# Last layer: every chunk's expert rows loaded plainly by SyncE and added by VectorE, instead of adding transfers from GpSimd

## The chip, the cores and the metric

The kernel runs on one core of one Trainium2 chip. The metric is the device time of one execution in microseconds (us); lower is better. Five engines run their own instruction lists and meet only at semaphores: TensorE (PE), VectorE (DVE), ScalarE (ACT), GpSimd (POOL) and SyncE (SP), which here only issues transfers.

## The reference

Two transformer layers run over 8 x 512 tokens of 128 features. Layer 0 is attention plus a mixture of 8 experts, of which each token uses two. Layer 1 attends over the 16 heads of one token and has a feed-forward part with blockwise 4-bit rounding:

```python
xn = _layernorm(x)
x = x + attention0(xn) + experts0(xn)      # experts0: sum of two experts' rows per token
xn = _layernorm(x)                         # layer 1 starts from the finished sum
q, kv = xn @ Wq + bq, (xn @ Wdown + bdown) @ Wup + bup      # 16 heads of 8
att = softmax(einsum('bthd,btgd->bthg', q, k) / sqrt(8))    # heads of one token against each other
out = einsum('bthg,btgd->bthd', att, v) @ Wout + bout
h = silu(fp4(xn) @ fp4(w_gate).T) * (fp4(xn) @ fp4(w_up).T)
x = x + out + fp4(h) @ fp4(w_down).T
```

`fp4` scales every 16 values by a sixth of their largest magnitude and rounds to a 4-bit grid. The rotation by position in layer 1 is the same for all heads of a token and drops out of the scores.

## The kernel before, in words

The program has three parts: a preparation and layer 0's attention (to about 530 us of the span), the experts (to about 796 us), and layer 1, the last layer (from there to the end, 1112.4 us). The experts write one weighted row per token and chosen expert to `ytok` in HBM, so each token has two rows there, k = 0 and k = 1. Layer 1 has to add both to `x_tok`, which stays in SBUF as 128 partitions x 32 tiles x 128 features (one tile is 128 tokens).

Layer 1 works on 16 pairs j of two tiles each; two pairs are one chunk c of 512 tokens, so there are 8 chunks. Each engine runs a loop over steps s, and in step s it does its piece of pair s - lag, with `pairs(s, lag)`. The order of the calls in that loop is the engine's order of work; nothing else schedules it. Once per chunk, at even s = 2c, VectorE runs `moments(c)`: the rows of the chunk must be complete, and `bn_stats` and `bn_aggr` give mean and variance. GpSimd turns these into scales (`scales`), ScalarE normalises, and the pairs of the chunk go through the pipeline in the next steps.

The pieces that this document speaks of, in the order in which VectorE does them in one step, by their tiles: `mx` and `sc` (`shift_scores`: largest score, then the subtraction), `x_scale` (the scale of the 4-bit blocks), `ht` (`h_shifted`), in even steps `moments`, `prod` (`qk_products`, seven eighths of the products of q and k), `o` (`pv_sum` k = 0), then the feed-forward pieces, `den`, and `o` again (`pv_sum` k = 1). ScalarE makes the exponentials `ex` from `sc`. GpSimd's order in a step is: `pv` (k = 0, the products of `ex` and the values, 128 x 2048), its eighth of `prod` (two instructions), `pv` (k = 1), `xu` and `xq`, in even steps `scales` (`ve`, `rstd`, `nmean`, `nmr`), `hu`, `hq`, and `on`. TensorE sums `prod` into scores (`add_products`, L1786), which `mx` waits for.

How the experts' rows come in before: chunk 0 by one plain transfer of SyncE into `y0`, and two adds of VectorE. Every other chunk comes by two transfers that GpSimd issues (`rows_in`, L1451, k = 0 at step 2c - 4 and k = 1 at step 2c - 2), which add in flight onto `x_tok`; the second waits for the first. GpSimd issues them ahead of its `pv` of that step. VectorE's `moments` then only waits for the second transfer.

Of the kernel before, what the change touches and what calls it, by code (L numbers as in the profile page):

```python
# [7 lines left out]
ACT, ALU, AX = mybir.ActivationFunctionType, mybir.AluOpType, mybir.AxisListType  # L8

B, T, F, H, D = 8, 512, 128, 16, 8  # L10
P = 128
TT = T // P
# [57 lines left out]
def build(nc, a, out):  # L70
# [33 lines left out]
    with ctx:  # L104
        def sb(name, shape, dt=FP32, stack=ctx):
            return stack.enter_context(nc.sbuf_tensor(name, shape, dt))
# [23 lines left out]
        def dram(name, shape, dt):  # L130
            return nc.dram_tensor(name, shape, dt, kind="Internal").ap()


        x_tok = sb("x_tok", [P, NT, F])
# [10 lines left out]
        ytok = dram("ytok", [2 * TOK + NS * CH + 1, F], FP32)  # L145
# [879 lines left out]
        class Layer1Constants:  # L1025

            def __init__(self, st, sem):
                def t(name, shape, dt=FP32):
                    return sb(f"{name}_c", shape, dt, st)

                self.wqkv = t("wqkv", [P, 3 * F])
                self.wdT, self.up, self.bd1 = t("wdT", [LAT, P]), t("up", [LAT + 1, 2 * F]), t("bd1", [LAT + 1, 1])
                self.bias32 = t("bias32", [1, 4 * F])
                self.brest, self.bpart = t("brest", [1, 2, 4 * F]), t("bpart", [1, 3, 4 * F], BF16)
                self.bias3, self.ones3 = t("bias3", [3, 4 * F], BF16), t("ones3", [3, P], BF16)
                self.wo, self.col, self.half_neg = t("wo", [P, F]), t("col", [P, 2]), t("half_neg", [P, TT])
                self.hq, self.y0 = t("hq", [P, 2, 2, 3 * P]), t("y0", [P, TT, 2, F])
                self.s_aw, self.s_fr = sem("attention_weights_loaded"), sem("frames_set")
                self.s_wp, self.s_wb, self.s_bs, self.s_b3 = (sem("weight_products"), sem("weight_product_ready"), sem("bias_step"),
                                                              sem("bias_rows_loaded"))  # L1040
# [316 lines left out]
        def layer1(st, sem, WT, first):  # L1357
            def t(name, shape, dt=FP32):
                return sb(f"{name}_1", shape, dt, st)
# [9 lines left out]
            wqkv, bias3, ones3, wo, col, half_neg, hq = first.wqkv, first.bias3, first.ones3, first.wo, first.col, first.half_neg, first.hq  # L1369
# [23 lines left out]
            hoT = t("hoT", [P, 2, 4, P])  # L1393
            oS = t("oS", [P, 2, 2, F])

            s_y0, s_x0 = sem("first_y_rows_loaded"), sem("first_rows_added")
            s_xa, s_st, s_mv, s_ps, s_rs, s_xn = [[sem(f"rows_added{p}_{k}") for k in range(2)] for p in range(2)], sem("stats_ready"), sem("moments_ready"), sem("pool_step"), sem("scales_ready"), sem("xn_ready")
            s_xp = sem("xn_in_psum")
            s_xb, s_xv, s_xs, s_xS, s_xt, s_xu, s_xq = (sem("x_step"), sem("x_scaled"), sem("x_shift_step"), sem("x_shift_ready"), sem("x_shifted"),
                                                        sem("x_rounded"), sem("x_quantised"))  # L1400
# [13 lines left out]
            def pairs(s, lag):  # L1414
                return [s - lag] if 0 <= s - lag < NP else []

            def chunks(s):
                return [s // 2] if s % 2 == 0 and 0 <= s // 2 < B else []
# [2 lines left out]
            h_psum = ps[:, U:U + 2, 0:I]  # L1421

            def layer1_sync(sp):
                sp.dma_start(first.y0[:, :, :, :], ytok[0:2 * T, :].rearrange("(i p k) f -> p i k f", p=P, k=2)).then_inc(s_y0, 16)
                for j in range(NP):
                    c, i = j // 2, 2 * (j % 2)
                    sp.wait_ge(s_oe, 2 * (j + 1))
                    sp.dma_start(out[c].rearrange("(i p) f -> p i f", p=P)[:, i:i + 2, :], oS[:, j % 2, :, :]).then_inc(s_out[j % 2], 16)
                for p in range(2):
                    sp.wait_ge(s_out[p], 16 * NP // 2)  # L1430

            def layer1_gpsimd(pool):
# [3 lines left out]
                def scales(c):  # L1436
# [5 lines left out]
                    link(nc.gpsimd.tensor_tensor(rstd[:, at], ve[:, :], half_neg[:, :], ALU.pow))  # L1442
                    link(nc.gpsimd.tensor_scalar(nmean[:, :], mv[:, at, 0], -1.0, None, ALU.mult))
                    nc.gpsimd.tensor_tensor(nmr[:, at], nmean[:, :], rstd[:, at], ALU.mult).then_inc(s_rs, 1)

                def rows_in(c, k):
                    if c == 0:
                        return
                    if k == 1:
                        pool.wait_ge(s_xa[c % 2][0], 16 * ((c + 1) // 2))  # L1450
                    nc.gpsimd.dma_start(x_tok[:, c * TT:(c + 1) * TT, :],  # L1451
                                        ytok[2 * T * c:2 * T * (c + 1), :].rearrange("(i p k) f -> p i k f", p=P, k=2)[:, :, k, :],
                                        accum_op=ALU.add).then_inc(s_xa[c % 2][k], 16)

                def x_back(j):
                    pool.wait_ge(s_xt, j + 1)
                    if j >= 1:
                        pool.wait_ge(s_xq, j)
                    nc.gpsimd.tensor_tensor(xu[:, :], xt[:, j % 2, :], xS[:, j % 2, :], ALU.subtract).then_inc(s_xu, 1)  # L1459
                    pool.wait_ge(s_xu, j + 1)  # L1460
                    if j >= 2:
                        pool.wait_ge(s_tr, j - 1)
                    nc.gpsimd.tensor_tensor(xq[:, j % 2, :, :].rearrange("p i (k c) -> p (i k) c", c=BLK),
                                            xu[:, :].rearrange("p (k c) -> p k c", c=BLK),
                                            xsc[:, j % 2, :].unsqueeze(2).to_broadcast([P, 2 * NBX, BLK]), ALU.mult).then_inc(s_xq, 1)

                def qk_products(j):
                    for k in range(2):
                        pool.wait_ge(s_qe, 2 * j + k + 1)
                        if j >= 2:  # L1470
                            pool.wait_ge(s_qs, j - 1)
                        head_product(nc.gpsimd, prod[:, j % 2, k, :], qkv[:, j % 2, k, 0:F], qkv[:, j % 2, k, F:2 * F], DV, D).then_inc(s_qmp, 1)

                def pv_product(j, k):
                    pool.wait_ge(s_ex, j + 1)
                    if j >= 1:
                        pool.wait_ge(s_pvr[k], j)
                    nc.gpsimd.tensor_tensor(pv[:, k, :].rearrange("p (h d g) -> p h d g", d=D, g=H),  # L1478
                                            ex[:, j % 2, k, :].rearrange("p (h g) -> p h g", g=H).unsqueeze(2).to_broadcast([P, H, D, H]),
                                            qkv[:, j % 2, k, 2 * F:3 * F].rearrange("p (d g) -> p d g", g=H).unsqueeze(1).to_broadcast([P, H, D, H]),  # L1480
                                            ALU.mult).then_inc(s_pv[k], 1)
# [21 lines left out]
                                            ALU.mult).then_inc(s_hq, 1)  # L1503

                for s in range(FIRST, LAST):
                    for c in chunks(s + 4):
                        rows_in(c, 0)
                    for c in chunks(s + 2):
                        rows_in(c, 1)
                    for j in pairs(s, 4):  # L1510
                        pv_product(j, 0)
                    for j in pairs(s, 3):
                        qk_products(j)
                    for j in pairs(s, 4):
                        pv_product(j, 1)
                    for j in pairs(s, 2):
                        x_back(j)
                    for c in chunks(s):
                        scales(c)
                    for j in pairs(s, 4):  # L1520
                        h_back(j)
                        head_output(j)

            def layer1_vector(dve):
# [1 line left out]
                hlink = Chain(dve, s_hb)  # L1526

                def moments(c):
                    if c == 0:
                        dve.wait_ge(s_y0, 16)  # L1530
                        for k in range(2):
                            if k == 1:
                                dve.wait_ge(s_x0, 1)
                            nc.vector.tensor_tensor(x_tok[:, 0:TT, :], x_tok[:, 0:TT, :], first.y0[:, :, k, :], ALU.add).then_inc(s_x0, 1)
                        dve.wait_ge(s_x0, 2)
                    else:
                        dve.wait_ge(s_xa[c % 2][1], 16 * ((c + 1) // 2))
                    for r in range(c * TT, (c + 1) * TT):
                        nc.vector.bn_stats(stats[:, r, :], x_tok[:, r, :]).then_inc(s_st, 1)
                    for r in range(c * TT, (c + 1) * TT):  # L1540
                        dve.wait_ge(s_st, r + 1)
                        nc.vector.bn_aggr(mv[:, r, :], stats[:, r, :]).then_inc(s_mv, 1)
# [298 lines left out]
        with stage() as (st, sem):  # L1841
            first = Layer1Constants(st, sem)
# [79 lines left out]
```

## Time and profile before

| | us |
|---|---|
| median of 3 runs (lowest, highest) | 1116.48 (1114.5, 1122.83) |
| the profiled execution, its own time | 1114.24 |
| span of the profiled execution | 1112.4 |
| of the span, layer 1 (from the first load of `ytok`) | 796.7 to 1112.4 |
| busy over the span: PE, DVE, ACT, POOL | 952.3, 859.3, 702.1, 655.7 |

All times of rows are from the profiled execution, in us from the start of its span; the 1.84 us between span and time lie outside. The busy times are sums over three parts with different limits, so the share that says what an edit in layer 1 is worth has to be read from a stretch of layer 1 alone.

### The profile page before, as it was taken

How to read it: one execution, taken by the hardware profiler on the slowest of the kernel's cores; microseconds unless marked ns; L12 is line 12 of the kernel's file. 1: busy time of each engine (PE TensorE's matmuls, PEld its weight loads, DVE VectorE, ACT ScalarE, POOL GpSimd, SP SyncE). 2: the span in 40 equal slices, each digit the busy share in tenths (PEclk: the TensorE clock that was granted, in tenths of full speed). 3: DMA queues.
4: the chain of work that ended last, by engine and by line, in shares of the span. 5: the costliest groups of instructions: out<-in, count | busy, mean ns of one | idle time of the engine just before them, and what ended most of it. 6: DMA issues, size and time to landing. Idle time of an engine off the chain costs nothing.

```text
span 1112.4 us, 16710 instructions
## 1 busy us (share of the span) xinstructions
PE 952.3 (86%) x4773; PEld 539.4 (48%) x4773; DVE 859.3 (77%) x1412; ACT 702.1 (63%) x1278; POOL 655.7 (59%) x619
## 2 busy tenths in 40 slices
PE   3675989999899999997599999989278999999994
PEld 2451223232333333332477767777146667776773
DVE  6575889988788888784577677777269999999992
ACT  4461666767676767676567767766156766767751
POOL 6751111144443334333457777776549999999894
PEclk9785899999999999999699999999679999999996
DMA  3673303040303132200534444432330111100000
GB/s 99 187 218 108 65 11 59 2 73 16 74 24 74 31 57 43 48 17 1 161 91 139 129 114 141 134 112 68 71 38 1 30 28 25 19 6 10 11 5 15
DMA packets 77802, 70.96 MB, mean 64 GB/s; under 512 B 14425, under 2 KB 68444, under 8 KB 76828
## 3 DMA queue, kind: packets, MB, share of 16 engines
q1 hardware_dynamic: 63324, 55.50, 19.6%
q0 software_dynamic: 12384, 14.04, 5.7%
q8 instruction: 35, 0.57, 0.2%
q10 hardware_dynamic: 2016, 0.50, 0.2%
q14 instruction: 43, 0.35, 0.1%
HBM read 50.86 MB, written 24.96 MB: 68 GB/s over the span
## 4 chain that ended last, share of the span: by engine, by line
POOL 19%; issue 14%; PE 7%; DMA 6%; DVE 2%; ACT 2%; SPq 0%; POOLq 0%; DVEq 0%; ACTq 0%
DMA ytok<-yt_e,dest_e 5%; POOL ytok L1152 5%; POOL pv L1478 4%; POOL hu L1496 2%; POOL w_lo_e L1146 2%; POOL prod L161 2%; PE ps L1293 2%; PE ps L1294 1%; PE ps L1295 1%; POOL xu L1459 1%; ACT w_hi_e L1175 1%; POOL rstd L1442 1%; POOL on L1489 1%; PE ps L1786 1%; POOL x_tok L1451 1%
## 5 line engine op out<-in xcount | busy, mean ns | idle before, releaser
L718 DVE TENSOR_REDUCE mx_a<-ps 128x1 f32<-128x512 f32 x512 | 323.5, 683 | 74.8 <-PE ps L913 73.0
L642 ACT ACTIVATE PR_a<-ps 128x512 f32<-128x512 f32 x512 | 272.3, 600 | 107.2 <-PE ps L933 99.9
L913 PE MATMUL ps<-KS,QZ 96*128 96x512 bf16 x512 | 202.6, 398 | 25.7 <-PEq L119 13.7
L933 PE MATMUL ps<-QZ,KS 99*128 99x512 bf16 x512 | 193.9, 384 | 11.1 <-ACT PR_a L642 9.4
L156 POOL TENSOR_TENSOR mrow_a<-nm_a,unit_col 16x128 bf16<-16x128 f32 x32 | 12.5, 389 | 252.7 <-ACT nm_a L648 252.7
L1478 POOL TENSOR_TENSOR pv<-ex,qkv 128x2048 f32<-128x2048 f32 x32 | 150.6, 4708 | 11.8 <-ACT ex L1709 11.7
L913 PEld LDWEIGHTS ps<-KS,QZ 96*128 96x128 bf16 x512 | 50.1, 98 | 187.8 <-DVE mx_a L718 136.7
L945 PE MATMUL ps<-PR_a,VA 128*32 128x512 f32 x1024 | 136.6, 605 | 0.7 <-ACT PR_a L642 0.7
L1146 POOL TENSOR_TENSOR w_lo_e<-raw_e,w_hi_e 128x512 fp32r<-128x512 f32 x69 | 88.7, 1301 | 62.3 <-ACT w_hi_e L1175 61.9
L1786 PE MATMUL ps<-prod,ident 128*128 128x256 f32 x512 | 114.2, 381 | 8.2 <-issue 7.5
L1152 POOL DMA_INDIRECT ytok<-yt_e,dest_e x92 | 94.9, 1032 | 31.5 <-issue 24.0
L1786 PEld LDWEIGHTS ps<-prod,ident 128*128 128x128 f32 x512 | 96.0, 190 | 24.2 <-issue 11.6
L1293 PE MATMUL ps<-x_hi_e,w_hi_e 128*128 128x512 f32 x184 | 79.4, 432 | 17.6 <-DVE h_e L1242 17.6
L1591 DVE TENSOR_REDUCE o<-pv 128x128 f32<-128x2048 f32 x32 | 72.2, 2258 | 12.7 <-POOL pv L1478 12.7
L933 PEld LDWEIGHTS ps<-QZ,KS 99*128 99x128 bf16 x512 | 49.8, 98 | 62.8 <-ACT PR_a L642 22.1
L1214 ACT CAST h_hi_e<-h_e 128x512 fp32r<-128x512 f32 x92 | 57.0, 620 | 36.1 <-DVE h_e L1242 36.1
L1242 DVE SCALAR_TENSOR_TENSOR h_e<-ps,bias_e,act_a_e 128x512 f32<-128x512 f32 x92 | 68.6, 745 | 12.2 <-ACT act_a_e L1193 11.6
L610 POOL DMA_INDIRECT xs<-xf_tok,place x64 | 62.7, 980 | 20.8 <-issue 16.2
L1279 DVE TENSOR_TENSOR h_lo_e<-h_e,h_hi_e 128x512 fp32r<-128x512 f32 x92 | 74.0, 805 | 0.1
L1294 PE MATMUL ps<-x_lo_e,w_hi_e 128*128 128x512 f32 x184 | 73.1, 398 | 0.0
L1295 PE MATMUL ps<-x_hi_e,w_lo_e 128*128 128x512 f32 x184 | 73.1, 397 | 0.0
L161 DVE TENSOR_TENSOR prod<-ps,qkv 128x1792 f32<-128x1792 f32 x32 | 63.2, 2014 | 5.3 <-ACT qkv L1688 5.2
(239 smaller groups left out, 1778.6 us busy)
## 6 DMA issues: line engine op xcount, KB each, us to landing
QZ<-qscr SPq DMA_DIRECT2D x96, 64.0 KB
xs<-in_blank SPq DMA_DIRECT2D x8, 759.0 KB, 6.6
xt_e<-xs SPq DMA_DIRECT2D x23, 264.0 KB, 3.7
raw_e<-in_W1a SPq DMA_DIRECT2D x23, 256.0 KB, 2.9
raw_e<-in_W1b SPq DMA_DIRECT2D x23, 256.0 KB, 3.4
raw_e<-in_W SPq DMA_DIRECT2D x23, 256.0 KB, 3.6
x_tok<-ytok POOLq DMA_DIRECT2D x14, 256.0 KB, 5.0
qscr<-part_p SPq DMA_DIRECT2D x16, 192.0 KB, 4.0
```

The source lines that it names most:

```text
L161: return eng.tensor_tensor(dst.rearrange("p (d h g) -> p d h g", h=H, g=H)[:, d0:d1, :, :], q.rearrange("p (d h) -> p d h", h=H)[:, d0:d1, ...
L642: nc.scalar.activation(PR[:, u % 2, j, :], ps[:, pos % 3, :], ACT.Exp, scale=scale).then_inc(s_pr, 1)
L718: nc.vector.reduce_max(mx[:, g % 2, col:col + 1], ps[:, max_bank(g, u, i), :], AX.X).then_inc(s_mxr, 1)
L913: nc.tensor.matmul(ps[:, max_bank(g, u, i), :], q[:, qt * P:(qt + 1) * P], kk, start=True, stop=True).then_inc(s_mxp, 1)
L933: nc.tensor.matmul(ps[:, pos % 3, :], k[:, kt * P:(kt + 1) * P], q, start=True, stop=True).then_inc(s_sc, 1)
L945: last = nc.tensor.matmul(ps[32 * j:32 * j + 32, AVB, :], VA[:, p, kt * H + 4 * j + g, at:at + 32], PR[:, u % 2, j, :], start=(g % 2 == 0 ...
L1146: nc.gpsimd.tensor_tensor(w_lo[s % NB][:, n, :], raw[s % 2][:, n, :], w_hi[s % NB][:, n, :].bitcast(FP32), ALU.subtract).then_inc(s_wlo, 1)
L1152: nc.gpsimd.indirect_dma_start(out=ytok[:, :], out_offset=bass.IndirectOffsetOnAxis(ap=dest[:, s % 4, i:i + 1], axis=0), in_=yt[:, s % 2, ...
L1293: nc.tensor.matmul(out, hi, m_hi, start=start, stop=False)
L1294: nc.tensor.matmul(out, hi, m_lo, start=False, stop=False)
L1478: nc.gpsimd.tensor_tensor(pv[:, k, :].rearrange("p (h d g) -> p h d g", d=D, g=H), ex[:, j % 2, k, :].rearrange("p (h g) -> p h g", g=H).u ...
L1786: last = nc.tensor.matmul(ps[:, SC, k * HH:(k + 1) * HH], ident[:, :], prod[:, j % 2, k, d * HH:(d + 1) * HH], start=d == 0, stop=d == D - 1)
```

## The change

The adding transfers of GpSimd are gone. SyncE loads both rows of every token of a chunk, 512 KB, by one plain transfer into one half of a double buffer `y_in`. Chunks 0 to 3 are asked for at the start, chunks 2 and 3 once the half they write is free; chunk 4 + j/2 behind the output of pair j, for even j. A load of chunk c waits for the adds of chunk c - 2 (`s_xa`). VectorE makes two adds of 128 x 512 in every `moments(c)`, both with `x_tok` and `y_in` as inputs, where before only chunk 0 had them; the second waits for the first, and `bn_stats` for the second.

```diff
@@ layer1_sync
-                sp.dma_start(first.y0[:, :, :, :], ytok[0:2 * T, :].rearrange("(i p k) f -> p i k f", p=P, k=2)).then_inc(s_y0, 16)
+                def rows_in(c):
+                    if c >= 2:
+                        sp.wait_ge(s_xa, 2 * (c - 1))
+                    sp.dma_start(first.y_in[:, c % 2, :, :, :], ytok[2 * T * c:2 * T * (c + 1), :].rearrange("(i p k) f -> p i k f", p=P, k=2)
+                                 ).then_inc(s_yin[c % 2], 16)
+
+                for c in range(4):
+                    rows_in(c)
                 for j in range(NP):
...
                     sp.dma_start(out[c].rearrange("(i p) f -> p i f", p=P)[:, i:i + 2, :], oS[:, j % 2, :, :]).then_inc(s_out[j % 2], 16)
+                    if j % 2 == 0 and 4 + j // 2 < B:
+                        rows_in(4 + j // 2)
@@ layer1_gpsimd
-                def rows_in(c, k):
-                    if c == 0:
-                        return
-                    if k == 1:
-                        pool.wait_ge(s_xa[c % 2][0], 16 * ((c + 1) // 2))
-                    nc.gpsimd.dma_start(x_tok[:, c * TT:(c + 1) * TT, :],
-                                        ytok[2 * T * c:2 * T * (c + 1), :].rearrange("(i p k) f -> p i k f", p=P, k=2)[:, :, k, :],
-                                        accum_op=ALU.add).then_inc(s_xa[c % 2][k], 16)
...
                 for s in range(FIRST, LAST):
-                    for c in chunks(s + 4):
-                        rows_in(c, 0)
-                    for c in chunks(s + 2):
-                        rows_in(c, 1)
@@ layer1_vector
                 def moments(c):
-                    if c == 0:
-                        dve.wait_ge(s_y0, 16)
-                        for k in range(2):
-                            if k == 1:
-                                dve.wait_ge(s_x0, 1)
-                            nc.vector.tensor_tensor(x_tok[:, 0:TT, :], x_tok[:, 0:TT, :], first.y0[:, :, k, :], ALU.add).then_inc(s_x0, 1)
-                        dve.wait_ge(s_x0, 2)
-                    else:
-                        dve.wait_ge(s_xa[c % 2][1], 16 * ((c + 1) // 2))
+                    rows = x_tok[:, c * TT:(c + 1) * TT, :]
+                    dve.wait_ge(s_yin[c % 2], 16 * (c // 2 + 1))
+                    for k in range(2):
+                        nc.vector.tensor_tensor(rows, rows, first.y_in[:, c % 2, :, k, :], ALU.add).then_inc(s_xa, 1)
+                        dve.wait_ge(s_xa, 2 * c + k + 1)
```

Where this falls in the orders of the engines: first VectorE, in an even step in the middle of layer 1, before and then after (operation, tiles written and read, shape; "ps" is PSUM).

```order
L1572 TENSOR_REDUCE mx<-ps 128x32
L1576 TENSOR_TENSOR sc<-ps,mx 128x512
...
L1616 TENSOR_TENSOR ht<-ps,hS 128x704
L1539 BN_STATS stats<-x_tok 128x6 x4
L1542 BN_AGGR mv<-stats 128x2 x4
L161 TENSOR_TENSOR prod<-ps,qkv 128x1792 x2
```

```order
L1564 TENSOR_REDUCE mx<-ps 128x32
L1568 TENSOR_TENSOR sc<-ps,mx 128x512
...
L1608 TENSOR_TENSOR ht<-ps,hS 128x704
L1528 TENSOR_TENSOR x_tok<-x_tok,y_in_c 128x512 x2
L1531 BN_STATS stats<-x_tok 128x6 x4
L1534 BN_AGGR mv<-stats 128x2 x4
L161 TENSOR_TENSOR prod<-ps,qkv 128x1792 x2
```

The two adds now stand between `ht` and the moments, ahead of `prod`. Next GpSimd, around the start of an even step, before and then after.

```order
L1500 TENSOR_TENSOR hq_c<-hu,hsc 128x2x352
L1489 TENSOR_TENSOR on<-o,rden 128x256
L1451 DMA x_tok<-ytok 128x4x128 x2
L1478 TENSOR_TENSOR pv<-ex,qkv 128x2048
L161 TENSOR_TENSOR prod<-qkv 128x256 x2
L1478 TENSOR_TENSOR pv<-ex,qkv 128x2048
```

```order
L1500 TENSOR_TENSOR hq_c<-hu,hsc 128x2x352
L1489 TENSOR_TENSOR on<-o,rden 128x256
L1478 TENSOR_TENSOR pv<-ex,qkv 128x2048
L161 TENSOR_TENSOR prod<-qkv 128x256 x2
L1478 TENSOR_TENSOR pv<-ex,qkv 128x2048
```

The two issues between `on` and `pv` are gone and nothing takes their place. Last SyncE in layer 1, as it is now; before it held one load into `y_c` and then the 16 outputs.

```order
L1427 DMA y_in_c<-ytok 128x4x256 x4
L1435 DMA out<-oS 128x2x128
L1427 DMA y_in_c<-ytok 128x4x256
L1435 DMA out<-oS 128x2x128 x2
L1427 DMA y_in_c<-ytok 128x4x256
```

Four loads stand ahead of the first output, and the other four between outputs.

## Rows read from the trace of the kernel before

**Rows 1.** Stretches of two steps: us; busy PE, PEld, DVE, ACT, POOL; granted clock; DMA.

```profile
896.48:931.58 35.10, 32.48 (x163) 24.24 (x162) 33.02 (x48) 23.71 (x43) 34.44 (x25) 1.00 0.15 23
1000.50:1034.29 33.79, 32.48 (x163) 24.24 (x162) 32.88 (x47) 23.71 (x43) 31.80 (x23) 1.00 0.03 8
```

**Rows 2.** Timeline of DVE, `mx` of four even steps: start, us, engine, line.

```profile
896.48 0.67 DVE L1572 TENSOR_REDUCE mx<-ps 128x32 f32<-128x512 f32 x1
...
931.58 0.68 DVE L1572 TENSOR_REDUCE mx<-ps 128x32 f32<-128x512 f32 x1
...
1000.50 0.68 DVE L1572 TENSOR_REDUCE mx<-ps 128x32 f32<-128x512 f32 x1
...
1034.29 0.68 DVE L1572 TENSOR_REDUCE mx<-ps 128x32 f32<-128x512 f32 x1
```

**Rows 3.** Timeline of POOL: the adding transfers' issues of one even step.

```profile
898.22 2.68 POOL L1451 DMA_DIRECT2D x_tok<-ytok  x2
```

**Rows 4.** Timeline of POOL in the even step of chunk 7, which has no issues.

```profile
1003.63 4.52 POOL L1478 TENSOR_TENSOR pv<-ex,qkv 128x2048 f32<-128x2048 f32 x1 [1.34 <-ACT ex L1709]
1008.11 1.21 POOL L161 TENSOR_TENSOR prod<-qkv 128x256 f32<-128x256 f32 x2
```

**Rows 5.** Timeline of DVE in the same step.

```profile
1003.91 0.86 DVE L1539 BATCH_NORM_STATS2 stats<-x_tok 128x6 f32<-128x128 f32 x4
...
1004.97 3.93 DVE L161 TENSOR_TENSOR prod<-ps,qkv 128x1792 f32<-128x1792 f32 x2
```

**Rows 6.** Timeline of DVE at the start of layer 1.

```profile
800.19 1.42 DVE L1534 TENSOR_TENSOR x_tok<-x_tok,y_c 128x512 f32<-128x512 f32 x2 [9.79 <-DMA y_c<-ytok]
...
802.43 0.36 DVE L1542 BATCH_NORM_AGGREGATE mv<-stats 128x2 f32<-128x6 f32 x4
...
810.06 0.42 DVE L1560 TENSOR_TENSOR xt<-ps,xS 128x256 f32<-128x256 f32 x1 [0.48 <-ACT xS L1651]
```

**Rows 7.** Timeline of POOL at the start of layer 1.

```profile
802.38 1.28 POOL L1451 DMA_DIRECT2D x_tok<-ytok  x1 [2.62 <-DMA x_tok<-ytok]
803.73 0.23 POOL L1441 TENSOR_SCALAR ve<-mv 128x4 f32<-128x4 f32 x1
```

**Rows 8.** DMA issues: KB each, us from issue to landing.

```profile
y_c<-ytok SPq DMA_DIRECT2D x1, 512.0 KB, 3.4
```

**Rows 9.** Timeline of POOL and of DVE in the experts' part.

```profile
704.24 1.29 POOL L1146 TENSOR_TENSOR w_lo_e<-raw_e,w_hi_e 128x512 fp32r<-128x512 f32 x1 [1.20 <-ACT w_hi_e L1175]
...
704.83 1.25 DVE L1279 TENSOR_TENSOR h_lo_e<-h_e,h_hi_e 128x512 fp32r<-128x512 f32 x1
...
707.32 0.68 DVE L1279 TENSOR_TENSOR h_lo_e<-h_e,h_hi_e 128x512 fp32r<-128x512 f32 x1
```

**Rows 10.** Timeline of POOL and of DVE in the preparation.

```profile
20.64 1.03 POOL L318 TENSOR_TENSOR xf_tok<-xnS_p,small_p 128x512 f32<-128x512 f32 x1
20.77 1.45 DVE L363 TENSOR_TENSOR xfS_p<-xnS_p,small_p 128x512 f32<-128x512 f32 x1 [1.63 <-POOL small_p L301]
21.63 1.60 POOL L324 TENSOR_TENSOR qkr_p<-qk_p,part_p 128x512 f32<-128x512 f32 x1
```

**Rows 11.** Timeline of POOL and of DVE in layer 0's attention.

```profile
131.65 0.42 POOL L597 TENSOR_TENSOR mrow_a<-nr_a,mrow_a 16x128 bf16<-16x128 f32 x1
131.73 1.85 DVE L761 TENSOR_TENSOR g_a<-g_a,ew_a 128x256 f32<-128x256 f32 x1
132.03 1.26 POOL L602 TENSOR_TENSOR x_tok<-x_tok,bo_a 128x512 f32<-128x512 f32 x1
```

**Rows 12.** Timeline of POOL and of DVE, again in the preparation.

```profile
44.77 2.71 POOL L296 TENSOR_TENSOR small_p<-small_p 128x12 f32<-128x12 f32 x1
...
46.03 0.69 DVE L406 TENSOR_TENSOR part_p<-qkr_p,part_p 128x512 bf16<-128x512 f32 x1 [0.58 <-ACT part_p L284]
```

**Rows 13.** PE in chunk 7's even step, and a stretch near the end (columns of rows 1).

```profile
1008.84 7.14 PE L1786 MATMUL ps<-prod,ident 128*128 128x256 f32 x32 [0.33 <-issue]
...
1088.00:1092.00 4.00, 2.87 (x14) 2.14 (x13) 0.67 (x1) 0.85 (x2) 4.00 (x2) 0.60 0.00 0
```

More of the change, by code:

```diff
@@ L1036, in __init__ @@
                 self.wo, self.col, self.half_neg = t("wo", [P, F]), t("col", [P, 2]), t("half_neg", [P, TT])
-                self.hq, self.y0 = t("hq", [P, 2, 2, 3 * P]), t("y0", [P, TT, 2, F])
+                self.hq, self.y_in = t("hq", [P, 2, 2, 3 * P]), t("y_in", [P, 2, TT, 2, F])
                 self.s_aw, self.s_fr = sem("attention_weights_loaded"), sem("frames_set")
@@ L1394, in layer1 @@
             oS = t("oS", [P, 2, 2, F])
-            s_y0, s_x0 = sem("first_y_rows_loaded"), sem("first_rows_added")
-            s_xa, s_st, s_mv, s_ps, s_rs, s_xn = [[sem(f"rows_added{p}_{k}") for k in range(2)] for p in range(2)], sem("stats_ready"), sem("moments_ready"), sem("pool_step"), sem("scales_ready"), sem("xn_ready")
+            s_yin, s_xa = [sem(f"y_rows_loaded{p}") for p in range(2)], sem("y_rows_added")
+            s_st, s_mv, s_ps, s_rs, s_xn = sem("stats_ready"), sem("moments_ready"), sem("pool_step"), sem("scales_ready"), sem("xn_ready")
             s_xp = sem("xn_in_psum")
```

## Prediction

> **What bounds the kernel now.** The page's totals mix three parts, so I read layer 1 by itself. First the stretches between two starts of `mx` in even steps, which is one turn of the pipeline for one chunk [rows 1, 2]. While chunks are being loaded, two steps take 35.10 us, and GpSimd is busy for 34.44 of them, VectorE for 33.02: GpSimd sets the pace. From step 14 on, with no loads left, the same work takes 33.79 us; GpSimd is busy for 31.80, VectorE for 32.88 of them, and VectorE's remaining gaps are mostly the short ones between dependent instructions: now VectorE sets the pace. The reader should see that the two engines are within 1.4 us of each other, so whatever leaves one and lands on the other buys little.
>
> Second the even step itself. GpSimd's two issues take 2.68 us [rows 3]. In step 14, without them, `pv` waits 1.34 us for the exponentials before it can start [rows 4]. So only 2.68 - 1.34 = 1.34 us of the issues are on the path, which agrees with the difference of the stretches, 35.10 - 33.79 = 1.31.
>
> Third, what a VectorE instruction with both inputs in SBUF does beside a GpSimd one, since the change adds twelve of these beside busy GpSimd work and layer 1 has none there now. The experts' part has 92, `h_lo` [rows 9]. Alone, one takes 0.68 us. Issued at 704.83 while GpSimd works on `w_lo` until 705.53, it takes 1.25 and ends at 706.08, 0.55 us after GpSimd. It did not run slower, it did not start: 512 elements need about 0.55 us, and all of them came after GpSimd's end. The preparation shows the same, and the order afterwards [rows 10]: a GpSimd instruction ends at 21.67, VectorE's waiting one at 22.22, again 0.55 later, and the 1.60 us of GpSimd's next, issued at 21.63, include a wait for VectorE. Two instructions that read SBUF this way go one after the other, and a waiting VectorE can get in between two of GpSimd's.
>
> **The change part by part.**
>
> *GpSimd's 14 issues go.* Three turns had them on the path (896.48 to 931.58, and its two neighbours of the same length within 0.1 us): 3 x 1.3 = 3.9 us. Those before lay in waits of the pipeline's filling, except at the start: `scales(0)` stood behind an issue that itself waited 2.62 us for the first adding transfer, and `ve` began at 803.73, while the moments were there at 802.43 + 0.36 = 802.79 [rows 6, 7]. That gives back some 0.8 us.
>
> *SyncE's loads.* Before, SyncE had one load and 16 outputs in layer 1. A 512 KB load took 3.4 us to land [rows 8]; chunk 0's is still the first in the queue, chunk 1's is asked for some 10 us ahead of its use and the others 30 us or more. Outputs queued behind a load wait at most for adds of a chunk that is due in about the same step, and an output buffer is used again two steps later. I put all this at 0; a load late by its full 3.4 us at the start would cost that once.
>
> *Two adds per chunk, unhindered.* Two cost 1.42 us [rows 6]. Chunk 0 had them. Chunk 1's fall into step 2, where GpSimd waits: 1.42 us go between the first `x_scale` and its `xt`, where VectorE sat idle for 0.48 [rows 6], so +0.9, which eats the 0.8 from above: together +0.1. Chunks 2 to 7, six of them, add 1.42 each to the engine that sets the pace once the issues are gone.
>
> *The same adds beside `pv`.* This is the term that decides. Step 14 shows the phase that an even step has without the issues: `pv` starts at 1003.63, and VectorE begins the moments at 1003.91 [rows 4, 5]. There the first add will be issued, 0.28 us behind a GpSimd instruction that reads two SBUF tiles until 1008.15. By the pattern of rows 9 it ends 0.55 us after that, 4.24 + 0.55 = 4.79 us after its issue. The second add waits for the first one's semaphore; meanwhile GpSimd's first `prod`, half of 1.21 us [rows 4], takes its turn, and the second add follows: 0.6 + 0.55. The moments start 4.79 + 1.15 = 5.9 us later than now. If the adds won the race, the sum would hardly change: the first would cost 0.7, `pv` would go ahead of the second, and that one would wait the 4.5. VectorE is in order, so `prod`, both `o` and the next `mx` move by the full 5.9. GpSimd has no need of that time: its `pv` k = 1 comes no later than now, and then it waits for `ex`.
>
> The odd step keeps its length, since VectorE bounds it without the issues. So six chunks cost 6 x 5.9 = 35.4 us.
>
> What the rows leave open is whether a `pv` of 4.5 us holds VectorE off to its end; the longest that did is of 1.3 to 1.6 us [rows 9, 10]. And one GpSimd instruction did not: a power of 2.71 us on 12 elements, in the midst of which a VectorE instruction of this kind ran in its usual 0.69 [rows 12]. I take `pv` to be like rows 9, as it streams 2048 elements from two tiles all through. The cost of an add lies between 1.42 us a chunk (no hold at all) and 11 us, where the second add misses its turn.
>
> The Trainium skill (SBUF — State Buffer, "Who interferes with whom") says that such a VectorE instruction and a GpSimd one that reads SBUF exclude each other for the whole instruction, the second blocking fully. By that rule `pv` costs the full 4.24 us of wait and the total is the one below; by the row of the power instruction, where the hold was shorter than the instruction, it would be anywhere down to 4.7 us over the time before.
>
> *TensorE.* Its sums over `prod`, 7.14 us from 1008.84 [rows 13], start about 4 us later, as they wait for VectorE's `prod`, which begins at 1004.97 now [rows 5]. The clock can fall in such a pause: late in layer 1, behind short pauses, the mean granted was 0.60 of 2.4 GHz, most of it at the lower level of 1.2 [rows 13]. The next `mx` moves by 5.9 us and the sums by 4, so some 2 to 3 us of a slower start are covered. Not covered, the whole at half clock: 7.1 - 3 = 4 us a chunk, 24 in all. I take 0.
>
> Sum: 35.4 - 3.9 + 0.1 = +31.6 us. On the profiled execution's 1114.24 that is 1145.8; its median lies 2.2 higher, at 1116.48, which gives 1148. I take **1147 us**.
>
> **The rivals.**
>
> *The adds cost only themselves* (GpSimd's `pv` lets VectorE in early, or doesn't hold it): 6 x 1.42 - 3.9 + 0.1 = +4.7, or 1121 us. For it speaks the power instruction; against it every streaming instruction of 512 elements. In between lie holds that end early, 1121 to 1140.
>
> *Faster, the side that I don't expect.* GpSimd sets the pace of the loading turns, its issues go, and VectorE takes the adds in the 0.5 to 1 us that it waits for `pv` in each step. All of the issues' path comes back: -3.9 - 0.8 = -4.7 us, 1112. It decides where VectorE's waits outlast the adds; they don't in step 14, where VectorE waits for nothing.
>
> The Trainium skill (DMA: Bandwidth & Descriptors, "SWDGE vs HWDGE vs iDMA") sends plain transfers to SP or ACT because GpSimd builds the descriptors of its own in software; by that page alone the outcome would be this gain.
>
> *Both turns missed.* The second add isn't ready when GpSimd's `prod` instructions change over, and it waits for the second `pv` too. In layer 0, VectorE's instruction issued at 131.73 did stand behind two of GpSimd's, to 133.58 [rows 11]. Then the second add ends 1.2 + 4.5 + 0.55 after the first, and a chunk costs 11 us: 6 x 11 - 3.8 = +62, or 1178. Against it: the first of those two GpSimd instructions covers only 16 partitions, and with whole ones [rows 10] VectorE got its turn.
>
> **How the numbers follow.** The forecast has 0.70, with 1138 to 1160 as its own range: below it a hold of a little less than `pv`, above it up to 2 us a chunk for the clock. The adds alone, 1121, have 0.14, holds that end early 0.06, both turns missed 0.06, the gain 0.04. To leave out no more than 2 in 10, the range goes from 1119 to 1162, down over the early holds to the bare adds. Two measurements of this kernel tell differences of about 1%, 11 us, from none: the gain and the bare adds both fall within it. So faster has 0.01, same 0.18, slower 0.81.
>
> **What would show it.** Right: the adds at 16 instead of 2, of which four take 0.69, six near 4.8 and six near 1.1 us; two steps with a chunk take 39.7 instead of 35.1 or 33.8; GpSimd waits for `ex` in every even and odd step; `ve` of chunk 0 comes 0.8 us earlier. Wrong: adds of 0.7 us beside a running `pv` (then 1121), or second adds of 5 us and more (then 1178). If the adds are as foretold and the time is still far off, TensorE's sums have become the bound, and the granted clock in the even steps must show it.

## The result, and the profile after

The kernel became slower, as forecast: 1149.42 us median of 4 runs (1143.51 to 1151.19) against 1118.08 of 4 (1114.5 to 1122.83), a ratio of 1.0262 with a 95% interval of 1.0216 to 1.0307. The prediction was 1147, from 1119 to 1162. The profiled execution took 1149.51 us, with a span of 1147.6.

Of the 35.2 us between the two spans, 5.0 lie ahead of layer 1, which begins at 801.75 instead of 796.71. Nothing is changed there: in the seven profiles of this study the same start falls anywhere from 792.0 to 801.8. I therefore compare layer 1 alone: 345.85 us against 315.69, that is +30.2.

Stretches of the kernel after: one of layer 1, then two turns of two steps that answer to rows 1, then two of 4 us inside the first turn (us; busy PE, PEld, DVE, ACT, POOL; granted clock; DMA share; GB/s).

```profile
801.75:1147.60 345.85, 282.48 (x1280) 208.90 (x1280) 300.30 (x384) 188.99 (x335) 260.44 (x176) 0.88 0.06 19
912.03:951.21 39.18, 34.50 (x167) 25.73 (x166) 38.56 (x49) 23.55 (x43) 33.22 (x23) 0.96 0.07 21
951.21:990.56 39.35, 34.66 (x159) 25.61 (x158) 38.29 (x49) 23.71 (x43) 32.31 (x23) 0.91 0.07 20
924.00:928.00 4.00, 3.61 (x10) 2.95 (x11) 4.00 (x3) 0.00 (x0) 2.20 (x1) 0.57 0.00 0
928.00:932.00 4.00, 4.00 (x20) 3.54 (x19) 3.90 (x8) 0.38 (x1) 2.08 (x4) 1.00 0.00 0
```

A turn takes 39.1 to 39.4 us where it took 33.8 or 35.1 [rows 1]. VectorE is busy for 38.56 of 39.18, 5.7 more than before, and GpSimd for 33.22, with time to spare: VectorE sets the pace alone. But part of this busy time is no work, as the next view shows.

All 16 adds of the kernel after (least, median and most ns of one).

```profile
L1528 DVE TENSOR_TENSOR x_tok<-x_tok,y_in_c x16: 682/992/4779, 805.5 to 1037.5; 128x512 f32<-128x512 f32 x16
```

Timeline of VectorE of the kernel after, two turns in the middle (start, us, engine, line; x2 is two instructions from the start of the first to the end of the second). The first add of chunk 4 stands alone once, then with its second.

```profile
912.03 0.68 DVE L1564 TENSOR_REDUCE mx<-ps 128x32 f32<-128x512 f32 x1
...
915.44 4.78 DVE L1528 TENSOR_TENSOR x_tok<-x_tok,y_in_c 128x512 f32<-128x512 f32 x1
...
915.44 5.80 DVE L1528 TENSOR_TENSOR x_tok<-x_tok,y_in_c 128x512 f32<-128x512 f32 x2
921.28 0.87 DVE L1531 BATCH_NORM_STATS2 stats<-x_tok 128x6 f32<-128x128 f32 x4
...
922.35 3.92 DVE L161 TENSOR_TENSOR prod<-ps,qkv 128x1792 f32<-128x1792 f32 x2
...
935.06 0.68 DVE L1564 TENSOR_REDUCE mx<-ps 128x32 f32<-128x512 f32 x1
...
951.21 0.68 DVE L1564 TENSOR_REDUCE mx<-ps 128x32 f32<-128x512 f32 x1
...
954.62 5.35 DVE L1528 TENSOR_TENSOR x_tok<-x_tok,y_in_c 128x512 f32<-128x512 f32 x2
...
973.78 0.67 DVE L1564 TENSOR_REDUCE mx<-ps 128x32 f32<-128x512 f32 x1
...
990.56 0.68 DVE L1564 TENSOR_REDUCE mx<-ps 128x32 f32<-128x512 f32 x1
```

Timeline of GpSimd of the same kernel (in brackets: idle time before, and what ended it).

```profile
915.16 4.51 POOL L1478 TENSOR_TENSOR pv<-ex,qkv 128x2048 f32<-128x2048 f32 x1 [1.35 <-ACT ex L1701]
919.63 2.09 POOL L161 TENSOR_TENSOR prod<-qkv 128x256 f32<-128x256 f32 x2
...
937.31 4.52 POOL L1478 TENSOR_TENSOR pv<-ex,qkv 128x2048 f32<-128x2048 f32 x1 [0.49 <-ACT ex L1701]
...
953.88 4.51 POOL L1478 TENSOR_TENSOR pv<-ex,qkv 128x2048 f32<-128x2048 f32 x1 [1.33 <-ACT ex L1701]
...
977.13 4.51 POOL L1478 TENSOR_TENSOR pv<-ex,qkv 128x2048 f32<-128x2048 f32 x1 [1.57 <-ACT ex L1701]
```

The two timelines are read side by side. `pv` runs from 915.16 to 919.67. The add is issued at 915.44, 0.28 us behind, and ends at 920.22, 0.55 after `pv`: the figures of rows 4, 5 and 9. Then GpSimd's two `prod` take 2.09 us instead of 1.21 [rows 4], because the second add goes between them, and that add ends 1.02 after the first. The moments begin 9.25 us after `mx`, before 3.41 [rows 2, 5]: +5.84. In every second turn `pv` starts earlier, 2.67 us after `mx` instead of 3.13, and the pair takes 5.35. The six pairs of chunks 2 to 7 take 5.68, 5.25, 5.80, 5.35, 5.80 and 5.36, together 33.2; those of chunks 0 and 1, with no `pv` beside them, 1.42 and 1.41.

Six unhindered pairs would take 8.5 us (6 x 1.42); the other 24.7 come on top. The profile counts them as busy too: nothing in the waits, and no idle time, points at them; only the duration of the adds, 4.78 against 0.69, does. That this is a hold, and by what, the experiments have to show.

TensorE's sums over `prod` in the two even steps of the kernel after, to rows 13.

```profile
924.39 8.68 PE L1778 MATMUL ps<-prod,ident 128*128 128x256 f32 x32 [4.36 <-DVE prod L161]
...
963.12 9.79 PE L1778 MATMUL ps<-prod,ident 128*128 128x256 f32 x32 [4.37 <-DVE prod L161]
```

The granted clock around the second of them (columns of the first table).

```profile
963.00:967.00 4.00, 3.88 (x9) 3.18 (x10) 4.00 (x3) 0.00 (x0) 1.92 (x1) 0.50 0.01 4
967.00:971.00 4.00, 4.00 (x16) 3.35 (x16) 3.90 (x8) 0.59 (x2) 2.36 (x4) 0.82 0.00 0
971.00:975.00 4.00, 4.00 (x25) 3.20 (x23) 3.93 (x5) 3.05 (x5) 3.75 (x6) 1.00 0.00 0
```

TensorE now stands still for 4.4 us ahead of them, against 0.33. In the first turn the clock granted from 924 to 928 is 0.57, most of it at the lower level of 1.2 GHz, and 1.00 in the next 4 us. In the second it is 0.50, then 0.82, and 1.00 only from 971 on. So the sums take 1.5 us longer than the 7.14 before in one turn and 2.7 in the next, and all six turns alternate like this (8.67 to 8.68, and 9.77 to 9.83). Why the lower level lasts longer in every second turn isn't shown. The `mx` behind them, at 935.06 and 973.78, does not wait: VectorE is busy without a gap.

The start of layer 1 in the kernel after: SyncE, VectorE and GpSimd, one fence each.

```profile
801.75 13.01 SPq L1427 DMA_DIRECT2D y_in_c<-ytok  x4
```

```profile
805.45 1.42 DVE L1528 TENSOR_TENSOR x_tok<-x_tok,y_in_c 128x512 f32<-128x512 f32 x2 [10.02 <-DMA y_in_c<-ytok]
...
812.96 1.41 DVE L1528 TENSOR_TENSOR x_tok<-x_tok,y_in_c 128x512 f32<-128x512 f32 x2
...
815.47 0.39 DVE L1552 TENSOR_TENSOR xt<-ps,xS 128x256 f32<-128x256 f32 x1
```

```profile
808.26 0.23 POOL L1450 TENSOR_SCALAR ve<-mv 128x4 f32<-128x4 f32 x1 [7.81 <-DVE mv L1534]
```

Counted from the start of layer 1, `ve` comes at 6.51 us, before at 7.02 [rows 7]; the first adds at 3.70, before at 3.48 [rows 6]; the first `xt`, which stands behind chunk 1's adds, at 13.72, before at 13.35 [rows 6]. Up to the first `mx` of chunk 0 the filling takes 0.9 us more than before, the steps from chunk 2's adds to the end of chunk 7's turn 28.9 more (235.46 against 206.57), and the tail 0.4 more: 30.2.

### The profile page after: what moved, and what is told of

The parts are those of the page before. It is cut to its first block, busy times and chain, and to the rows that moved or that the text cites. A ratio compares the mean times of both kernels' runs of the same rounds, so it can differ in the third digit from the quotient of the medians.

```text
span 1147.6 us, 16718 instructions
## 1 busy us (share of the span) xinstructions
PE 971.2 (85%) x4773; PEld 549.9 (48%) x4773; DVE 894.3 (78%) x1426; ACT 701.7 (61%) x1278; POOL 643.2 (56%) x605
## 4 chain that ended last, share of the span: by engine, by line
POOL 18%; issue 15%; PE 8%; DVE 6%; DMA 5%; ACT 1%; POOLq 0%; SPq 0%; DVEq 0%; ACTq 0%
DMA ytok<-yt_e,dest_e 5%; POOL ytok L1152 5%; POOL pv L1478 5%; POOL hu L1496 2%; PE ps L1293 2%; POOL w_lo_e L1146 2%; POOL prod L161 2%; PE ps L1294 2%; PE ps L1295 2%; POOL xu L1459 1%; ACT w_hi_e L1175 1%; DVE o L1583 1%; POOL on L1489 1%; DVE x_tok L1528 1%; DVE prod L161 1%
## 5 line engine op out<-in xcount | busy, mean ns | idle before, releaser
L1478 POOL TENSOR_TENSOR pv<-ex,qkv 128x2048 f32<-128x2048 f32 x32 | 144.4, 4513 | 25.8 <-ACT ex L1701 25.8
L1778 PE MATMUL ps<-prod,ident 128*128 128x256 f32 x512 | 126.8, 410 | 28.8 <-DVE prod L161 26.8
L1778 PEld LDWEIGHTS ps<-prod,ident 128*128 128x128 f32 x512 | 104.9, 208 | 48.3 <-DVE prod L161 28.9
```

The lines of the kernel that those rows point to most:

```text
L1778: last = nc.tensor.matmul(ps[:, SC, k * HH:(k + 1) * HH], ident[:, :], prod[:, j % 2, k, d * HH:(d + 1) * HH], start=d == 0, stop=d == D - 1)
```

## The experiments

The theory is the prediction's: an add with both inputs in SBUF, issued behind a GpSimd instruction that reads SBUF, does not start until that one has ended. Its rivals: the adds are dear by themselves wherever they stand; the loss comes from something else that the change brought (the loads, the shape of the loop); or VectorE is only slowed while `pv` runs, not held to its end. The first four kernels were timed against the kernel before at 1115.9 us (25 runs), the fifth against 1115.48 (17 runs).

**e1_after_scores: the same adds, 2 us earlier in the step.** They stand behind `sc`, where GpSimd waits for the exponentials.

```diff
@@ layer1_vector
-                def moments(c):
+                def add_rows(c):
                     rows = x_tok[:, c * TT:(c + 1) * TT, :]
...
+
+                def moments(c):
...
                     for j in pairs(s, 4):
                         shift_scores(j)
+                    for c in chunks(s):
+                        add_rows(c)
```

> The changed kernel with one edit: the two adds of a chunk stand directly behind the subtraction sc, ahead of x_scale, so that they come before GpSimd's pv instead of just behind its start. Same adds, same loads, same waits. Theory (an add with both inputs in SBUF can't start while a streaming GpSimd instruction runs): the first add may wait for the end of `on`, some 0.5 us, the second is free; 1.75 us a chunk instead of 5.5, six chunks 10.5, less the issues' 3.9 and about 1 us in the filling: +5.6 us on the kernel before, a ratio of 1.005, adds of 0.7 to 1.3 us. Rival (the adds wait for their data, or are slow wherever they stand): adds stay at 4.8 us and the ratio at 1.026.

Measured: 1119.47 us, a ratio of 1.0034 (1.0014 to 1.0055). All adds of this kernel, then its VectorE, its GpSimd and a turn.

```profile
L1528 DVE TENSOR_TENSOR x_tok<-x_tok,y_in_c x16: 661/691/1002, 799.8 to 1005.6; 128x512 f32<-128x512 f32 x16
```

```profile
935.31 1.41 DVE L1528 TENSOR_TENSOR x_tok<-x_tok,y_in_c 128x512 f32<-128x512 f32 x2
```

```profile
934.69 0.63 POOL L1489 TENSOR_TENSOR on<-o,rden 128x256 f32<-128x256 f32 x1
936.66 4.49 POOL L1478 TENSOR_TENSOR pv<-ex,qkv 128x2048 f32<-128x2048 f32 x1 [1.34 <-ACT ex L1705]
```

```profile
933.99:968.77 34.78, 32.26 (x163) 23.99 (x162) 34.16 (x49) 23.57 (x43) 31.87 (x23) 1.00 0.08 23
```

The pair now begins as `on` ends, at 935.32; both adds have begun when `pv` starts at 936.66, and they take 1.41. Layer 1 takes 320.2 us, 4.6 more than before where the change took 30.2 more. So the place, not the adds, costs some 25.6 of the 30.2 us; with the same loads, the same bytes and the same instructions the rest is +0.3%. In one turn `on` was still running, until 900.65, and an add issued at 900.20 took 1.00: it ended 0.55 after `on`. The wait for `on` that was expected in every turn came in this one alone.

**e2_one_input: the same place, but an instruction with one SBUF input.** One reduction over the two loaded rows stands for both adds (the rows that `x_tok` held are left out).

```diff
-                    for k in range(2):
-                        nc.vector.tensor_tensor(rows, rows, first.y_in[:, c % 2, :, k, :], ALU.add).then_inc(s_xa, 1)
-                        dve.wait_ge(s_xa, 2 * c + k + 1)
+                    nc.vector.tensor_reduce(rows, first.y_in[:, c % 2, :, :, :].rearrange("p i k f -> p i f k"), AX.X, ALU.add).then_inc(s_xa, 2)
+                    dve.wait_ge(s_xa, 2 * c + 2)
```

> The changed kernel with the two adds replaced, in the same place, by one VectorE reduction that sums the two expert rows of y_in and writes x_tok; it leaves out x_tok's own rows, so it reads one SBUF input (1024 elements). It waits for the same load. Theory (two SBUF inputs are what GpSimd holds off): about 1.2 us each, next to a running pv or not; 6 x 1.2 - 3.9 = +3.4 us on the kernel before, 1.003. Rival (VectorE waits there for the load, or any work in this place is held up by GpSimd): the reduction takes or waits 4 us and more, and the ratio stays near 1.02.

Measured: 1118.67 us, a ratio of 1.0028 (1.0 to 1.0057). All eight reductions, then one beside its `pv`: VectorE, GpSimd.

```profile
L1527 DVE TENSOR_REDUCE x_tok<-y_in_c x8: 1227/1234/1249, 804.0 to 1007.8; 128x512 f32<-128x1024 f32 x8
```

```profile
938.61 1.24 DVE L1527 TENSOR_REDUCE x_tok<-y_in_c 128x512 f32<-128x1024 f32 x1
```

```profile
938.16 4.53 POOL L1478 TENSOR_TENSOR pv<-ex,qkv 128x2048 f32<-128x2048 f32 x1 [1.35 <-ACT ex L1700]
```

The reduction reads both rows from the buffer, 1024 elements, in the midst of a `pv`, and takes 1.24 us, as it does for chunk 0 with no `pv` there. Four of the eight stand within a `pv` like this one. But a reduction is also another operation than an add; whether that is why it isn't held off, VectorE's `prod` of the kernel before tells. It is a TENSOR_TENSOR like the adds, with one input in PSUM. Its two instructions take 3.93 us from 1004.97 on, begun in the midst of the `pv` that ends at 1008.15 [rows 4, 5], and no less in the filling, where no `pv` runs yet:

```profile
816.63 4.03 DVE L161 TENSOR_TENSOR prod<-ps,qkv 128x1792 f32<-128x1792 f32 x2 [4.00 <-ACT qkv L1688]
```

So it is the second SBUF input that meets GpSimd, and not the operation. The Trainium skill (SBUF — State Buffer, "Who interferes with whom") says that a VectorE instruction with at most one SBUF input, in no two-port mode, doesn't contend with GpSimd; these four agree, with 1.23 to 1.25 us each.

**e3_no_adds: the loads and no adds.** A write of one element frees the buffer in their place (the experts' rows are left out of the sum).

```diff
-                    rows = x_tok[:, c * TT:(c + 1) * TT, :]
                     dve.wait_ge(s_yin[c % 2], 16 * (c // 2 + 1))
-                    for k in range(2):
-                        nc.vector.tensor_tensor(rows, rows, first.y_in[:, c % 2, :, k, :], ALU.add).then_inc(s_xa, 1)
-                        dve.wait_ge(s_xa, 2 * c + k + 1)
+                    nc.vector.memset(first.y_in[:, c % 2, 0, 0, 0:1], 0.0).then_inc(s_xa, 2)
```

> The changed kernel without the adds: the experts' rows are left out of the sum, the loads and VectorE's wait for them stay, and a VectorE memset of one element per partition frees the buffer. It measures the first half of the change alone, the issues that GpSimd no longer makes. Theory: -3.9 us in the three loading turns and up to -0.8 at the start, 0.996 of the kernel before; two steps of a chunk take 33.8 us. Rival (the time comes from the plain loads, which arrive late): the ratio stays above 1.01.

Measured: 1113.19 us, a ratio of 0.997 (0.9947 to 0.9993). One turn, then the only wait of VectorE in the odd step ahead of its end, and GpSimd's `pv` that it waits for.

```profile
888.59:922.39 33.80, 32.48 (x163) 24.24 (x162) 32.90 (x48) 23.69 (x43) 31.80 (x23) 1.00 0.08 24
```

```profile
913.50 2.29 DVE L1580 TENSOR_REDUCE o<-pv 128x128 f32<-128x2048 f32 x1 [0.35 <-POOL pv L1478]
```

```profile
908.92 4.54 POOL L1478 TENSOR_TENSOR pv<-ex,qkv 128x2048 f32<-128x2048 f32 x1
```

All turns have the 33.7 to 33.8 us that rows 1 show for the one without loads. From step 4 to 16 the time is 202.68 against 206.57: there the issues were worth 3.9 us, no more, and SyncE's loads cost nothing. Layer 1 as a whole is 6.6 us shorter; the other 2.7 lie in the filling, where chunk 0's two adds are gone too, and in the tail. In the turns the loss of the change is the adds alone.

**e4_split_pv: the instruction that holds, cut in two.** `pv` k = 0 as two instructions of half the heads, everything else as in the change (what waits for a `pv` counts two for each). If an add is held to the end of the *instruction*, the first must end after the first half and the second after the second half. If it is held until all of `pv`'s work is done, or slowed in proportion, nothing of that shows.

```diff
+                    parts = 2 if k == 0 else 1
+                    n = H // parts
+                    for m in range(parts):
-                    nc.gpsimd.tensor_tensor(pv[:, k, :].rearrange("p (h d g) -> p h d g", d=D, g=H),
+                        ins = nc.gpsimd.tensor_tensor(pv[:, k, :].rearrange("p (h d g) -> p h d g", d=D, g=H)[:, m * n:(m + 1) * n],
...
-                                            ALU.mult).then_inc(s_pv[k], 1)
+                                                      ALU.mult).then_inc(s_pv[k], 2 // parts)
```

> The changed kernel with GpSimd's pv for k = 0 made by two instructions of 128 x 1024 instead of one of 128 x 2048. Theory (a waiting add starts when the GpSimd instruction ends): the first add takes about 2.6 us instead of 4.8, and the second, which finds the second half running, about 2.9 instead of 1.0; together and in the total almost the same, 1148 us. Rival (an add beside pv is slowed by sharing, or is held for a fixed time): the first add stays near 4.8.

Measured: 1147.67 us for the one profiled execution, a span of 1145.9. All adds, then a pair on VectorE (the first alone, then both) and GpSimd beside it.

```profile
L1531 DVE TENSOR_TENSOR x_tok<-x_tok,y_in_c x16: 681/2555/2720, 803.8 to 1033.4; 128x512 f32<-128x512 f32 x16
```

```profile
913.60 2.61 DVE L1531 TENSOR_TENSOR x_tok<-x_tok,y_in_c 128x512 f32<-128x512 f32 x1
...
913.60 5.35 DVE L1531 TENSOR_TENSOR x_tok<-x_tok,y_in_c 128x512 f32<-128x512 f32 x2
```

```profile
913.32 5.09 POOL L1481 TENSOR_TENSOR pv<-ex,qkv 128x1024 f32<-128x1024 f32 x2 [1.33 <-ACT ex L1704]
```

No add takes over 2.72 us any more, and the pairs are 0.1 to 0.5 us shorter than they were, 4.94 to 5.37. The first add is let in between the halves, which take 5.09 us with it instead of 4.51, and the second waits for the second half, which ends at 918.41, 0.54 ahead of its own end at 918.95. An add beside `pv` is held as long as the GpSimd instruction that has begun.

**e5_spread_issues: GpSimd keeps its adding transfers, one in each even step from 6 to 12.** The kernel before issues two in one even step, 2.68 us, where its wait for `ex` covers 1.34 [rows 3, 4]. Here the others go into the filling and step 4, and chunk 1 comes as chunk 0 does.

```diff
@@ layer1_gpsimd, of the kernel before
+                ISSUES = {FIRST: ((2, 0), (3, 0)), 1: ((2, 1), (3, 1), (4, 0)), 3: ((4, 1),), 4: ((5, 0), (5, 1)),
+                          6: ((6, 0),), 8: ((6, 1),), 10: ((7, 0),), 12: ((7, 1),)}
                 for s in range(FIRST, LAST):
-                    for c in chunks(s + 4):
-                        rows_in(c, 0)
-                    for c in chunks(s + 2):
-                        rows_in(c, 1)
+                    for c, k in ISSUES.get(s, ()):
+                        rows_in(c, k)
```

> The kernel before with its adding transfers kept for chunks 2 to 7, but issued at other steps: eight while the pipeline fills, then one in each of the even steps 6, 8, 10 and 12, where two or one stood; chunk 1 is loaded plainly by SyncE and added by VectorE in step 2, where GpSimd waits. Theory (in an even step pv waits 1.34 us for the exponentials, so one issue is free and only the second costs): the three loading turns take 33.8 us instead of 35.1, -3.9 us, and the filling stays within 1 us; 0.996 of the kernel before. Rival (an issue costs its 1.3 us on GpSimd wherever it stands, or the filling loses what the turns gain): 1.000 or more.

Measured: 1114.22 us, a ratio of 0.9978 (0.9961 to 0.9995). An even step with one issue on GpSimd, the `mx` that begins that turn, and the turn.

```profile
901.08 1.35 POOL L1451 DMA_DIRECT2D x_tok<-ytok  x1
902.48 4.52 POOL L1478 TENSOR_TENSOR pv<-ex,qkv 128x2048 f32<-128x2048 f32 x1
```

```profile
899.34 0.68 DVE L1571 TENSOR_REDUCE mx<-ps 128x32 f32<-128x512 f32 x1
```

```profile
899.34:933.15 33.81, 32.47 (x163) 24.23 (x162) 32.88 (x47) 23.71 (x43) 33.10 (x24) 1.00 0.09 16
```

`pv` starts 3.14 us after `mx`, where it starts 3.13 after it with no issue at all [rows 2, 4]: one issue fits into the wait for the exponentials. The turn has the 33.8 us of e3 with the experts' rows added, and from step 4 to 16 the 3.9 us came back as expected (202.72 against 206.57). The ratio is only half the way to the expected 0.996: the filling became 0.8 us longer, so layer 1 takes 312.7 us, 2.9 less than before. This version beats the kernel before by 0.2%, and by the two ratios the changed one by 2.8%.

## Why the prediction was right, and where it was not

**The mechanism** was right, and so was its sign: the first add ends 0.55 us after `pv`'s end (4.78 us foretold as 4.79), the second behind GpSimd's first `prod`, and no second add missed that turn. e1 and e2 take away either the running `pv` or the second input, and all but 4.6 and 1.3 of the 30.2 us are gone; e4 shows that the end of the instruction lets the add in. No semaphore stands between the adds and `pv`: the two engines meet here without one. What the rows left open, whether a `pv` of 4.5 us holds like one of 1.3, is settled: it does. The rule of the Trainium skill that the prediction weighed (SBUF — State Buffer, "Who interferes with whom") is borne out here by 4.78 us. Against it stand the power instructions of the preparation: in the one of rows 12, and in another of 2.01 us at 29.05 on 128 x 8 elements, VectorE ran two instructions of this kind in 0.68 to 0.69 us each. There the measurement decides, and why it differs is open.

**The issues' path,** −3.9 us: e3 measured −3.9. The rival of a gain got this part right and nothing else. The Trainium skill (DMA: Bandwidth & Descriptors, "SWDGE vs HWDGE vs iDMA") sends plain transfers to SP or ACT; the 3.9 us of e3, before any add is paid, agree with it.

**Six chunks at 5.9 us,** 35.4: too much by 2.2. The pairs took 33.2, a mean of 5.54. The prediction took the phase of step 14 for all turns; in every second one `pv` starts 0.45 to 0.56 us earlier, and the second add needs 1.02 to 1.03, not 1.15.

**The odd step keeps its length:** wrong, in both directions, and this step had a reason that failed. It took VectorE to bound the odd step once the issues are gone. In e3, with the issues gone, VectorE still waits there for `pv` (0.35 us) and GpSimd waits for nothing: odd steps take 16.6. Where VectorE is delayed in the even step, GpSimd gets ahead and that wait vanishes: in e1 and e2 the odd steps of these turns take 16.15 to 16.23 (but for the first in e1, 17.29), so in e1 1.4 us of adds lengthen a turn by 1.0 only, 34.78 against 33.80. In the kernel after three odd steps have 16.15 (951.21 - 935.06 = 16.15), but the other three 16.8 (990.56 - 973.78 = 16.78).

**TensorE's clock at 0:** the fall came as weighed, to 0.50 and 0.57, and the next `mx` was covered as said. Where the lower level lasted longer, it still left a trace behind that cover. ScalarE's timeline of the kernel after, at the start of an odd step of 16.78:

```profile
974.85 0.27 ACT L1711 COPY oS<-ps 128x128 f32<-128x128 f32 x1 [0.88 <-PE ps L1798]
975.13 1.28 ACT L1701 ACT_TABLE_LOAD   x1
976.42 0.63 ACT L1701 ACTIVATE ex<-sc 128x512 f32<-128x512 f32 x1
```

Behind sums of 9.79 us the output of TensorE is late, ScalarE waits 0.88 for it and loads its table for `ex` after that, so `pv` starts 3.35 us into the step and not 2.25 as in the step at 935.06. The difference of the two kinds of odd step, 0.63 us in three turns, is 1.9 us. e4 repeats the pattern: odd steps of 16.15 behind sums of 8.9 us, of 17.3 behind sums of 10.2. That TensorE is the cause is read from this and from the waits; no run isolates it.

Together, for the turns of chunks 2 to 7: even steps +33.4 and odd steps −0.6, both against e3, and issues −3.9, which is the measured 28.9; the prediction had 31.5.

**The start,** +0.1: measured +0.9. `ve` gained 0.5 and not 0.8, as the first load's rows were there 0.2 us later. That this comes from the loads behind it in the queue is not shown: with three of them the adds came 3.6 to 3.7 us after the start of layer 1, in e5 with a single one 3.9. Chunk 1's adds ate the 0.5 and 0.4 more. Another 0.5 us came in ahead of the first `mx`, which waits for TensorE in both kernels. The eight matmuls ahead of the first sums over `prod` take 3.28 us (823.25 to 826.53) where they took 2.73 (817.88 to 820.61), and the clock granted beside them is lower. First the kernel before, then after:

```profile
818.00:822.00 4.00, 4.00 (x16) 2.68 (x15) 3.56 (x3) 2.66 (x7) 0.62 (x1) 0.98 0.00 0
```

```profile
823.00:827.00 4.00, 4.00 (x12) 2.35 (x11) 3.23 (x3) 1.77 (x5) 0.62 (x1) 0.74 0.00 0
```

The tail, which the sum left out, is 0.4 us longer; why is open.

So layer 1 became 30.2 us longer and not 31.6. That the two lie so close is partly luck: the terms were off by up to 2 us, the start and the tail one way, the even and odd steps the other. The medians differ by 31.3, which the spread of the runs does not tell from either.

## What to carry to other kernels

Before moving work to VectorE, look at what GpSimd runs at that very moment: an instruction with two SBUF inputs can pay the rest of GpSimd's instruction there, as these adds did with up to 4.78 us for 0.69 of work, and the profile books that as busy time. What helped is a place where GpSimd waits for something else (e1), or one input less (e2, which would still have to get `x_tok`'s own rows into the sum). And where two engines are within some per cent of each other, first ask how much of a removed piece fits into a wait that is there anyway: half of the issues did, and spreading them (e5) brought the turns to the length that they have without any.

## What the runs showed of the hardware that I had not expected

A pause of 4.4 us cost TensorE 1.5 or 2.7 us of its next sums: behind one, the granted clock was 0.57 for 4 us and then 1.00; behind the next it was 0.50 and 0.82 before it was 1.00 again. The length of the pause alone doesn't decide it: in e5 the sums behind a pause of 1.08 us took 8.66 us once, and in the kernel before, behind a pause of the same 1.08, 7.14. A waiting add also holds GpSimd in its turn: two `prod` of 1.21 us took 2.09. And parts of the program that no edit touched put the start of layer 1 anywhere within 10 us, which is more than four of the five experiments changed the time by; only stretches of layer 1 tell such edits apart in a single profile.
